# Third tile's transpose ahead of the first store, and fifteen filler products on TensorE

### What does this kernel compute?

```python
xn = _layernorm(x, axis=-1)                      # x: 10000 x 512
deg = segment_sum(ones, dst, N)                  # with self loops
dinv = rsqrt(deg)
h = xn @ W                                       # graph layer
q = softmax((xn @ W_in + b_in) per head @ Wq)    # W_in @ Wq is folded into one weight
k = (xn @ W_in + b_in) per head @ Wk             # softmax over nodes comes later
```

### What does the change do?

On SyncE the two stores of tile 0 are called one step later in the loop, behind the transpose of tile 2; all other stores keep their place. On TensorE fifteen products of the float32 identity with slices of `win` go to a PSUM bank whose contents nobody reads before they are overwritten; they stand at the end of the preamble, ahead of the first `h_product`, which waits for the weights.

```diff
+BUSY_AT_START = 15
...
-                over_tiles(sp, U, [(1, transpose), (2, store_halves), (0, store), (5, load, 5), (-2, load_out)])
+                def store_first(t):
+
+                    if t.j is None and t.base == 0:
+                        store(t)
+
+                def store_others(t):
+                    if t.j is not None or t.base > 0:
+                        store(t)
+
+                over_tiles(sp, U, [(1, transpose), (-1, store_first), (2, store_halves), (0, store_others),
+                                   (5, load, 5), (-2, load_out)])
...
                 last.then_inc(brow_ps, 1)
+                for n in range(BUSY_AT_START):
+                    nc.tensor.matmul(ps_q[:, 1, :], keep.ident[:], win[:, n % KD, :], start=True, stop=True)
                 over_tiles(pe, U, [(0, h_product), (-3, q_transposes), (0, qk_product), (0, bias_row),
```

### Where does the old version spend its time?

The page is one execution under the profiler, slowest core; times in us unless marked ns, Lnnn a source line. Parts: engine busy times, 40 slices in busy tenths (PEclk is TensorE's granted clock), DMA queues, the critical chain, the costliest instruction groups (busy, mean ns, idle before and its releaser), DMA issues. The chain is left out here.

```text
span 1067.3 us, 22026 instructions
## 1 busy us (share of the span) xinstructions
PE 989.4 (93%) x5516; PEld 531.9 (50%) x5516; DVE 795.6 (75%) x2141; ACT 727.8 (68%) x1609; POOL 585.0 (55%) x1080
## 2 busy tenths in 40 slices
PE   4899999999999999979999878999999999999973
PEld 3344444444444444434444444666665665665641
DVE  5677777777777777755555863588888888888886
ACT  4877777777777777635555435777777777777852
POOL 4444444333433343324444403788888888888893
PEclk9899999999999999989999988999999999999998
DMA  4588888888888888748899933123333333323112
GB/s 154 140 253 245 242 243 243 244 244 246 244 242 243 242 242 243 220 132 241 244 237 234 248 91 89 60 91 109 110 100 106 112 100 106 110 98 112 59 60 90
DMA packets 180388, 183.34 MB, mean 172 GB/s; under 512 B 100973, under 2 KB 103654, under 8 KB 180312
## 3 DMA queue, kind: packets, MB, share of 16 engines
q1 hardware_dynamic: 174740, 171.88, 53.8%
q0 software_dynamic: 5120, 10.50, 4.7%
q10 hardware_dynamic: 452, 0.10, 0.0%
HBM read 74.25 MB, written 87.47 MB: 152 GB/s over the span
## 5 line engine op out<-in xcount | busy, mean ns | idle before, releaser
L792 PE MATMUL ap_h<-w_hi,a_xT 128*128 128x512 f16 x632 | 191.1, 384 | 11.6 <-DVE w_lo L577 7.8
L806 PE MATMUL ap_qk<-w_hi,a_xT 128*128 128x512 f16 x632 | 188.1, 379 | 0.0
L374 POOL TENSOR_TENSOR a_q<-a_q,a_total 128x256 f32<-128x256 f32 x79 | 54.6, 691 | 136.3 <-DVE a_total L496 136.2
L1745 PE MATMUL cp_z<-k_logits 128*128 128x264 f16 x948 | 120.8, 278 | 1.5 <-DVE k_logits L1814 1.4
L792 PE MATMUL ap_h<-w_lo,a_xT 128*128 128x512 f16 x316 | 121.4, 384 | 0.0
L1779 PE MATMUL cp_o<-k_logits 128*128 128x512 f16 x474 | 116.9, 383 | 4.0 <-DVE k_logits L1832 4.0
L806 PE MATMUL ap_qk<-w_lo,a_xT 128*128 128x512 f16 x316 | 119.8, 379 | 0.0
L1725 PE MATMUL cp_a<-k_logits,qT_hi 128*128 128x512 f16 x316 | 107.5, 384 | 2.0 <-PEq L1031 2.0
L2024 POOL TENSOR_TENSOR k_logits<-k_logits 128x512 f32<-128x512 f32 x79 | 108.4, 1372 | 1.5 <-ACT c_x L1868 1.5
L792 PEld LDWEIGHTS ap_h<-w_hi,a_xT 128*128 128x128 f16 x632 | 62.1, 99 | 87.6 <-DMA a_xT<-a_x 12.4
L1745 PEld LDWEIGHTS cp_z<-k_logits 128*128 128x128 f16 x948 | 92.9, 98 | 17.3 <-DVE k_logits L1801 4.4
(11 more groups left out here) (318 smaller groups left out, 2519.8 us busy)
## 6 DMA issues: line engine op xcount, KB each, us to landing
a_x<-in_x SPq DMA_DIRECT2D x78, 256.0 KB, 2.9
x_table<-a_x SPq DMA_DIRECT2D x78, 256.0 KB, 2.1
y_table<-a_x SPq DMA_DIRECT2D x78, 256.0 KB, 2.0
w_hi<-y_table SPq DMA_DIRECT2D x78, 256.0 KB, 2.7
out_x<-k_logits SPq DMA_DIRECT2D x78, 256.0 KB, 2.0
w_hi<-x_table SPq DMA_DIRECT2D x40, 256.0 KB, 4.1
h_table<-a_h SPq DMA_DIRECT2D x39, 256.0 KB, 2.1
h_table<-g SPq DMA_DIRECT2D x39, 256.0 KB, 2.0
```

What stands on the lines that cost most here:

```text
L374: nc.gpsimd.tensor_tensor(heads(qb[:, q, :]), heads(qb[:, q, :]), total[:, t.slot(R), :].unsqueeze(2).to_broadcast([P, HEADS, SLICE]), ALU ...
L792: last = nc.tensor.matmul(ps_h[:, b, :], xT[:, b, half, k * P:(k + 1) * P], ws[:, k, D:2 * D], start=(k == 0 and n == 0), stop=(k == KD - ...
L806: last = nc.tensor.matmul(ps_qk[:, b, :], xT[:, b, half, k * P:(k + 1) * P], ws[:, k, 0:D], start=(k == 0 and n == 0), stop=(k == KD - 1 a ...
L1745: last = nc.tensor.matmul(ps_z[:, 0:ZC], xs[:, b, k * P:(k + 1) * P], ws[:, k, :], start=(k == 0 and n == 0), stop=(k == KD - 1 and n == 2))
```

### How long did it take before?

| what | value |
|---|---|
| time, median of 3 runs (lowest, highest) | 1068.44 us (1067.61, 1074.49) |
| profiled execution: its own time, its span | 1069.14 us, 1067.3 us |
| TensorE, VectorE, ScalarE, GpSimd busy | 93%, 75%, 68%, 55% |
| granted TensorE clock at 16-20, 20-24, 24-28 and 28-32 us | 1.00, 0.90, 0.50, 0.50 |
| the same at 32-36, 36-40, 40-50, 50-60 and 60-80 us | 0.82, 1.00, 0.85, 0.98, 1.00 |
| TensorE busy at 50-60, 60-80 and 80-120 us | 10.00, 20.00, 40.00 us |
| transposing DMA from issue to landing, 20-62 us, median of 6 | 3.4 us |

### What did the forecast say?

TensorE runs without a gap from 53.20 us, so a later start there should reach the end: 0.6 us delay plus up to 1.7 us half clock, taken as 1.2 us, giving 1069.6 us, range 1066.2 to 1072.6 us.

### What happened to the run time?

Slower: a run takes 0.56% more time than it did.

The change made the kernel slower by a little over half a per cent: 1075.18 us against 1068.67 us, medians of 22 runs each, ratio 1.0056 with a 95% interval of 1.0037 to 1.0075, which is 6.0 us (4.0 to 8.0 us). My range ended at 1072.6 us.

What follows compares the result with a forecast made beforehand.

Steps and rivals of the forecast that it cites:

- The fillers' length: Start of TensorE's work: fifteen float32 products at 0.86 us each take about 12.9 us, from 20.38 to 33.3 us.
- What they delay: First tile: degree products start about 38.7 us instead of 36.35 us, delaying inverse roots, first two stores and fourth transpose.
- The pause moves one tile on: Third tile's gap nearly vanishes, and it ends at 50.4 us instead of 53.20 us; a 3.4 us gap precedes the fourth.
- The landing of the fourth transpose: Issued about 50.4 us behind the second store, it lands 3.4 us later, at 53.8 us; fourth tile starts 0.6 us late.
- The half-clock stretch: Behind the gap ahead of the fourth tile, a fall of TensorE's clock, if it comes, costs 1.7 us.
- The sum: TensorE's stream behind the fourth tile's start runs 0.6 to 2.3 us late, taken as 1.2 us.
- within 1%: Whole kernel: no change by the 1% measure, chance 0.98; faster or slower by over 1%, 0.01 each.

### Why was the prediction wrong?

The cause of the slowdown, outright: the fifteen fillers run 5.0 us past the wait that they fill, so the degree products and all that hangs on them, down to the fourth tile's transpose, come 2.5 us later, and that transpose had only 0.1 us to spare. The fourth tile's first products therefore start 2.5 us later than before. They then run at half clock, since the new order of the stores moved TensorE's pause from ahead of the third tile to ahead of the fourth, and that costs another 2.65 us. Together the fifth tile starts 5.2 us late, and TensorE, which goes on without a gap from there, carries 5.11 us of it to the end of the first pass (470.74 instead of 465.63 us). The measured loss, 0.56%, is 6.0 us (4.0 to 8.0 us). Two terms of my sum were too small: the fourth tile's delay, which I had at 0.6 us, and the half clock behind the pause, which I counted at 0.6 us.

- **The fillers' length: right.** I took 0.86 us for one float32 product of 512 columns, from such products late in the pass, and 33.3 us for the end of fifteen. They ran from 20.27 to 33.24 us, 0.865 us each. The wait that they fill had ended at 28.20 us in the kernel before. The Trainium skill, page "FP8 and Floating Point Precision", section "TensorE Precision Notes", says that a true FP32 product makes four passes through the array; the trace agrees, 0.865 us against 0.216 us for a float16 product of the same width.
- **What they delay: right.** The degree products start at 38.84 us (I said 38.7 us) instead of 36.35 us, and the inverse roots, the two stores and the fourth transpose follow; the transpose is issued at 50.54 us (I said 50.4 us) instead of 48.04 us. The scaling of the first rows of h on ScalarE, which waits for these roots, starts at 42.78 us instead of 40.29 us. With the new order and nine fillers, which end when the weights are ready, the fifth tile starts 1.8 us late instead of 5.2 us.
- **The pause moves one tile on: right.** I forecast that the third tile would lose nearly all of its pause and the fourth get one. The third has 1.03 us where it had 3.75 us, since its transpose took 4.1 us to land and not 3.4 us, and the fourth has 4.25 us. I had the third tile ending 2.8 us earlier than before; it ended 1.9 us earlier (at 51.3 us instead of 53.20 us), and these were lost at once, because the fourth tile waits for a transpose that the earlier start doesn't move: with the new order alone the third tile started 3.3 us earlier and the fourth at the same time as before.
- **The landing of the fourth transpose: the first step that failed.** I said that it would land 3.4 us after its issue, at 53.8 us, so that the tile would start only 0.6 us late; that takes it that in the kernel before it landed at 51.4 us, with 1.8 us of slack. The 3.4 us were the median of six transposes in the kernel before, which took 3.1 to 5.1 us. The fourth itself took 5.1 us, before as after. Here is the kernel before, with two of the transfers issued from 47.5 to 50 us (KB each, time to landing in us):

```profile
dinv_table<-k_logits ACTq DMA_DIRECT2D x1, 39.5 KB
a_xT<-a_x SPq DMA_TRANSPOSE x1, 5.1
```

  So it landed at 48.04 + 5.1 = 53.1 us, when TensorE came free at 53.20 us. The third tile's end hid a transpose that was already due, with 0.1 us to spare, and the whole 2.5 us went through. That is 1.9 us of my miss of 4.0 us at the fifth tile. The changed kernel and its four variants all have 5.0 or 5.1 us for it too.
- **The half-clock stretch: mechanism right, size and chance off; the second step that failed, and the other 2.05 us of the miss.** I put it at 0 to 1.7 us and took about a third of that. After the pause the granted clock was (the figure ahead of the last two in each line; before it the start and end of the stretch, its length, and each engine's busy time and instructions):

```profile
54.00:56.00 2.00, 0.30 (x1) 0.13 (x2) 1.97 (x4) 1.67 (x4) 0.71 (x3) 0.56 0.90 283
56.00:58.00 2.00, 2.00 (x6) 0.76 (x5) 1.80 (x5) 0.97 (x2) 1.84 (x3) 0.50 1.01 345
58.00:60.00 2.00, 2.00 (x7) 0.67 (x5) 0.15 (x1) 0.00 (x0) 0.88 (x3) 0.50 0.91 229
```

  0.50 is 1.2 GHz. The fourth tile took 8.05 us instead of 5.40 us, 2.65 us more. The kernel before had such a stretch as well, behind the third tile's pause:

```profile
48.00:50.00 2.00, 2.00 (x6) 0.72 (x5) 0.65 (x3) 1.77 (x3) 1.12 (x3) 0.50 0.89 249
```

  It made that tile 1.7 us longer and cost nothing in the end: the fourth tile's halves weren't there before 53.1 us anyway. Moving the pause moved the stretch to a tile with nothing to hide it. That this is the clock and not the DMAs' new order was shown by filling the new pause: with the new order, no fillers at the start and five filler products ahead of the fourth tile the clock stayed at 1.00 behind it, the fourth tile took 5.41 us, and the kernel took 1068.08 us, ratio 1.0003 (0.9977 to 1.0029). With the new order, no fillers and the pause left open, the fourth tile's products for h took 4.29 us instead of 2.59 us, 1.70 us more. In the three traces that have the new order and an open pause there the stretch cost 1.70, 2.18 and 2.65 us. The Trainium skill, page "TensorE: Matmul & The Clock Gate", section "What's actually happening", says that a gate passes half or all of the pulses by how busy the array has been lately; the trace agrees in the two levels, 0.50 and 1.00.
- **The sum.** I had 0.6 us of delay and up to 1.7 us of half clock, 1.2 us in all; the terms measured 2.54 us (from the start of the preamble's last products, to be free of each execution's own start) and 2.65 us. Apart, the new order cost 1.76 us and the fillers 3.32 us at the start of the fifth tile, together 5.08 us; the close agreement with 5.19 us for both is partly luck, as the stretches differ from one execution to the next. The forecast "within 1%" held, and the range, 1066.2 to 1072.6 us, didn't.

The fillers did one thing they could do: the granted clock stayed at 1.00 from 20 to 50 us and the first tile's 24 products took 5.2 us instead of 7.7 us. Since they ended 5.0 us after the old start, the tile still ended 2.5 us later. What stays open: why the fourth transpose takes 5.1 us, why the half-clock stretch differs in length, and the difference between 5.1 us at the second pass's start and the 6.0 us of the whole, which lies inside the interval.

### What carries over to other kernels?

Work that fills an engine's wait must end before the wait does: here 7.8 us of waiting held nine float32 products of 512 columns, and fifteen, which ended 5.0 us after the wait, delayed what hung on the first tile by 2.5 us. Before you make an early tile faster, look up when the next tile's own input lands, by that transfer's time and not by a median; in this kernel it landed 0.1 us before it was needed, so the third tile's gain could only turn into the fourth's wait. Behind each of the five pauses of 3.5 to 5.2 us ahead of a third or fourth tile TensorE lost another 1.7 to 2.65 us to the half clock, and whether that reached the end depended on whether the next tile's input was already there.

### What did the runs show of the hardware that wasn't expected?

- The half-clock stretch behind a pause is not of one length. After pauses of 3.54, 3.75, 4.25, 4.90 and 5.20 us the twelve h products took 5.10, 4.29, 5.09, 4.29 and 4.78 us, against 2.59 us at full clock; the time doesn't follow the pause's length. After pauses of 0.57 to 1.42 us the clock stayed at 1.00.
- A transposing DMA of one size took 5.0 to 5.1 us for the fourth tile in all six traces, and 3.2 to 4.1 us for the third. In the kernel before (3.4 and 5.1 us) both are issued behind two stores and a load, within 1.9 us. One thing that the longer one has beside it and the other has not is the table of inverse roots (39.5 KB), which goes out of ScalarE's queue about 0.15 us ahead of it. Whether that makes it longer wasn't tried.
- The second pass, untouched by any of the edits, took between 153.4 and 160.3 us in six profiled executions, from its first product to the products of the peaks; the scatter of the whole times, 1064.25 to 1076.14 us for the kernel before in 22 runs, is wider than every effect told of here.
